# A segment-sum kernel of four graph layers: the picking products stream 256 columns of the split table instead of 192

## The diff under test

The picking product reads four 64-column pieces beginning at the block's first one, so three parts of its block and one piece of the next block. It writes 256 columns; two products fill a bank of PSUM. ScalarE's copy takes the first 192 columns of each product, as four pieces of 192 in place of two of 384.

```diff
         T3 = ZA[:, 0:NB * W3 // 2].bitcast(BF16).rearrange("p (b w) -> p b w", w=W3)
+        T3d = ZA[:, 0:NB * W3 // 2].bitcast(BF16).rearrange("p (b w) -> p b w", w=D)
...
                         for j in range(C):
-                            to = ps[2 + 2 * (u % 2) + j // 2][:, (j % 2) * W3:(j % 2 + 1) * W3]
+                            to = ps[2 + 2 * (u % 2) + j // 2][:, (j % 2) * 4 * D:(j % 2 + 1) * 4 * D]
                             last = nc.tensor.matmul(to, oht(u)[:, j * P:(j + 1) * P],
-                                                    T3[:, bass.ds(blk[0][u], 1), :], start=True, stop=True)
+                                                    T3d[:, bass.ds(blk[0][u] * 3, 4), :], start=True, stop=True)
...
                         nc.scalar.copy(EV[u // 2][:, (u % 2) * C * W3:(u % 2 + 1) * C * W3].rearrange(
-                            "p (h w) -> p h w", h=2),
-                            ps2[1 + u % 2][:].rearrange("p (h w) -> p h w", h=2)[:, :, 0:2 * W3]).then_inc(q["ev"], 1)
+                            "p (j w) -> p j w", j=C),
+                            ps2[1 + u % 2][:].rearrange("p (j w) -> p j w", j=C)[:, :, 0:W3]).then_inc(q["ev"], 1)
```

## The program it belongs to

```python
edge_index = jnp.stack([src, dst])
# layer 0, twice (_sage_conv)
msg = h[src]
summed = jax.ops.segment_sum(msg, dst, num_segments=n_nodes)
cnt = jax.ops.segment_sum(jnp.ones((src.shape[0],), h.dtype), dst, num_segments=n_nodes)
agg = summed / jnp.maximum(cnt, 1.0)[:, None]
return agg @ W_l.T + b + h @ W_r.T
# layer 1, three times (_propagate)
messages = norm[:, None] * x[col]
return jax.ops.segment_sum(messages, row, num_segments=n)
...
x = _layernorm(x + _L0_gnn_ref(...), axis=-1)
x = _layernorm(x + _L1_gnn_ref(edge_index, x), axis=-1)
x = _layernorm(x + _L2_gnn_ref(...), axis=-1)   # attention over edges
x = _layernorm(x + _L3_gnn_ref(...), axis=-1)   # a small network for each edge
```

## The kernel as it stood

| | before |
|---|---|
| time, median of 3 runs | 18231.95 us (18223.07 to 18246.58) |
| profiled execution, its own time / its span | 18205.87 us / 18204.1 us |
| granted TensorE clock, mean of the span | 0.743 |
| busy: PE / DVE / ACT / POOL | 12661.2 / 12053.0 / 6678.4 / 6097.3 us |
| picking products (L928): first and last start | 3843.8 and 10240.7 us |
| DMA: HBM read / written | 1193.57 / 980.15 MB |

### Profiler output for the unedited kernel

How to read it: one execution, slowest core, us unless ns; L and a number is a source line. 1 busy time by engine, 2 the same in 40 slices (tenths; PEclk the granted TensorE clock), 3 DMA queues, 4 the chain that set the end, 5 groups by cost and what they waited for, 6 DMA issues and landing times. The chain is left out here.

```text
span 18204.1 us, 364394 instructions
## 1 busy us (share of the span) xinstructions
PE 12661.2 (70%) x82800; PEld 9431.9 (52%) x82801; DVE 12053.0 (66%) x53426; ACT 6678.4 (37%) x15897; POOL 6097.3 (33%) x6481
## 2 busy tenths in 40 slices
PE   2666665347657547646656656888877888699998
PEld 2555554324543334333333335777767777466665
DVE  6766665445876875787787787888878888622222
ACT  0122221035027016206305303666656666333333
POOL 0466666700730740460470371233312333100000
PEclk9655555566569566657657757999989999799999
DMA  4000002376554556664564564633347333211111
GB/s 182 18 23 23 23 23 72 117 238 252 154 121 185 156 114 257 196 144 153 164 149 147 165 152 138 215 94 94 92 121 228 95 94 92 49 51 48 50 49 45
DMA packets 1294207, 2178.25 MB, mean 120 GB/s; under 512 B 170128, under 2 KB 944976, under 8 KB 1293520
## 3 DMA queue, kind: packets, MB, share of 16 engines
q1 hardware_dynamic: 999888, 1423.12, 23.0%
q0 software_dynamic: 293888, 751.22, 16.9%
HBM read 1193.57 MB, written 980.15 MB: 119 GB/s over the span
## 5 line engine op out<-in xcount | busy, mean ns | idle before, releaser
L994 POOL DMA_INDIRECT work<-msg,gidx x2720 | 2621.5, 964 | 4646.6 <-ACT gidx L983 3913.5
L1060 PE MATMUL ps<-work,za 128*128 128x192 bf16 x10880 | 1847.7, 348 | 1771.0 <-DVE za L1012 1068.7
L941 DVE TENSOR_SCALAR work<-ps,iota_p 128x512 bf16<-128x512 f32 x2720 | 1991.3, 749 | 1159.0 <-PE ps L891 1146.3
L951 ACT CAST work<-ps 128x768 bf16<-128x768 f32 x2720 | 2108.3, 800 | 1215.3 <-PE ps L928 1192.5
L1060 PEld LDWEIGHTS ps<-work,za 128*128 128x128 bf16 x10880 | 1292.4, 132 | 2168.3 <-DVE za L1012 1176.8
L928 PE MATMUL ps<-za,work 128*128 x10880 | 1755.2, 298 | 682.0 <-DVE work L941 652.1
L1012 DVE TENSOR_SCALAR za<-iota,za 128x128 bf16<-128x128 bf16 x10880 | 2143.6, 286 | 25.2 <-ACT za L986 25.2
L928 PEld LDWEIGHTS ps<-za,work 128*128 128x128 bf16 x10880 | 1016.5, 115 | 1721.2 <-issue 1672.6
L555 POOL DMA_INDIRECT rec_a<-work x1568 | 1579.1, 1007 | 826.3 <-DVE work L446 439.0
L1308 POOL DMA_INDIRECT work<-msg,gidx x1088 | 1028.1, 945 | 2109.6 <-ACT gidx L1318 1842.2
L1600 DVE TENSOR_TENSOR za<-iota,loc_b 128x512 f32<-128x512 bf16 x544 | 376.3, 692 | 1775.2 <-PE ps L1683 1774.7
(11 more groups left out here) (264 smaller groups left out, 23875.8 us busy)
## 6 DMA issues: line engine op xcount, KB each, us to landing
msg<-work SPq DMA_DIRECT2D x1360, 384.0 KB, 2.4
work<-oh_kept_b SPq DMA_DIRECT2D x408, 512.0 KB, 3.9
msg<-work SPq DMA_DIRECT2D x544, 264.0 KB, 2.8
za<-oh_kept_a SPq DMA_DIRECT2D x272, 512.0 KB, 3.9
oh_kept_a<-work SPq DMA_DIRECT2D x272, 256.0 KB, 2.5
oh_kept_b<-work SPq DMA_DIRECT2D x272, 256.0 KB, 2.5
work<-msg,gidx POOLq DMA_INDIRECT x3808
rec_a<-nodes SPq DMA_DIRECT2D x68, 576.0 KB, 16.4
```

The costliest lines, as they stand in the source:

```text
L941: nc.vector.tensor_scalar(oht(u), ps[u % 2], iota_p[:], None, ALU.is_equal).then_inc(q["oht"], 1)
L951: nc.scalar.copy(EV[u // 2][:, (u % 2) * C * W3:(u % 2 + 1) * C * W3].rearrange("p (h w) -> p h w", h=2), ps2[1 + u % 2][:].rearrange("p ( ...
L994: pool.indirect_dma_start(M[u][:, k * C * W3:(k + 1) * C * W3], None, msg3[:, :], bass.IndirectOffsetOnAxis(gidx[u][:, k:k + 1], 0)).then_ ...
L1060: last = nc.tensor.matmul(ps[4 + u % 4][:, 0:W3], S[u % 4][:, j * P:(j + 1) * P], m[:, j * W3:(j + 1) * W3], start=(j == 0), stop=(j == C ...
```

## Forecast, written ahead of the run

Picking passes were taken as bound by VectorE at 2.4 GHz and TensorE at 1.2 GHz; about -100 us without keep and near zero with keep gave 18,130 us, range 17,930 to 18,400 us.

## Measured

Change in run time: -0.22%.

| | before | after |
|---|---|---|
| time, median | 18231.95 us (11 runs: 18217.98 to 18246.58) | 18187.36 us (11 runs: 18176.26 to 18200.54) |
| ratio to before | | 0.9978, 95% interval [0.9968, 0.9987] |
| profiled execution, own time / span | 18205.87 / 18204.1 us | 18199.58 / 18197.8 us |
| three passes without keep, first to last copy (L951, L952) | 576.9, 595.5, 595.4 us | 578.9, 577.8, 578.6 us |
| their granted clock | 0.90, 0.83, 0.83 | 0.98, 0.98, 0.98 |

What follows compares the result with a forecast made beforehand.

Steps and rivals of the forecast that it cites:

- That the clock would rise in the passes without the stores: Three picking passes without keep, 1,632 groups: TensorE, some 10 points busier, was expected at the high clock nearly throughout.
- the sum: Picking passes without keep: 8 x 0.87 + 1.2 = 8.2 us for eight groups, 1.02 us each against 1.07 to 1.10.
- the price of the added columns at the high clock: Picking products: 256 more columns a group take 0.11 us at 2.4 GHz, of which 0.02 to 0.03 us on the path.
- run back to back, 4.23 us for five: VectorE's comparisons at 2.4 GHz: no gaps, so a group takes 0.85 us and VectorE is the bound.
- the forecast gain: Three picking passes without keep, 1,632 groups: about -100 us from the high clock.
- near zero: Two picking passes with keep, 1,088 groups: the middle between 150 us gained at high clock and 140 us lost at today's.
- The way to the other side: Picking passes: clock does not rise, low-clock groups pay 0.21 us, others 0.02; about 18,490 us; no chance of its own.

## Looking back

### Why the time fell by 44.6 us and not by 102

**The main cause.** The kernel's five picking passes stream a table through TensorE. In the three that store no one-hot matrices the 64 useless columns a product kept TensorE's clock up: the granted clock went from 0.83 to 0.98, eight groups from 8.80 to 8.53 us on the mean, and the three passes together from 1788 us (second trace of the kernel before) to 1735 us. This is the net of what the clock gave back and what the columns cost. With three products of 512 columns, read by nobody, put into TensorE's standstill at the load of the block numbers, and products, layout and address as before, the clock of these passes was 1.00, the three took 1640 us and the kernel 17901.9 us: so the low clock had cost these passes 149 us. The same filling on top of the change gave 1712 us: so the wider products cost 73 us where there is no clock left to win. Without the filling the change stood at 1735 us, so 23 us of falls were left. 149 less 23 less 73 are the 53 us that these passes gained. That neither the outputs' places nor the form of the copy or of the address brought the gain was shown with all three as in the change but 192 columns a product: the kernel took 18259.6 us, more than before, at a clock of 0.82 to 0.83. With 256 columns it took 18187.4 us.

The page "TensorE: Matmul & The Clock Gate" of the Trainium skill says, in its section "HAM oscillation — how this bites in real kernels", that a kernel whose short bursts of products are cut by waits for DMA, of 3 to 5 us there, falls back to the low clock in every round, and it advises a loop that keeps TensorE busy, or padding. This case's traces agree on the pattern and on padding, and show it with a shorter wait than the page's: with a stall of 1.2 us in every eight groups (an eight, 8.8 us), 56 of the 67 eights of a pass held a fall; with padded products 13 of 67, and with the stall partly filled 1 of 67.

**That the clock would rise in the passes without the stores** was right: forecast was the high clock "nearly throughout", measured 0.98. But the sum priced every eight groups as if at the high clock. In 39 of 201 eights of these passes the clock still fell, and these took about 9.07 us on the mean instead of 8.43: some 25 us that the sum had at nothing.

**The step that failed is the price of the added columns at the high clock.** The prediction put 0.02 to 0.03 us a group on the path, since comparisons "run back to back, 4.23 us for five", and took the rest for slack beside VectorE. They do not run back to back. Two comparisons in a row take 1.41 us, one alone 0.75, so one can start 0.66 us after the other, and five would take about 3.4 us; the other 0.8 us of that very row were waits. TensorE works in order, and the spread that a comparison needs stands behind the picks of an earlier group: picks, spread, comparison and the picks that wait for it form a loop that yields two groups. Before, it took 1.74 us with VectorE idle for 0.33 us; after, 1.86 us with 0.45 us idle. Eight groups without a fall of the clock went from 8.08 to 8.43 us, 0.043 us a group, of which 0.03 us an eight are the address. The prediction had 8.2 us for all eights; measured were 8.43 us for four fifths of them and about 9.07 us for the others, 8.54 us on the mean. Over 204 eights this makes 70 us: about 47 of them because an eight at the high clock takes 8.43 us and not 8.2 (39 for the columns with their address, 0.35 us an eight against a forecast 0.16, the rest for the eight before the change, which takes 8.08 us and not 8.0), and about 25 because of the falls that stayed. That is more than the 57 us that are missing from the forecast gain, since on the other side the kernel before was usually slower in these passes than the trace that the forecast read (1788 us and not 1768, its second pass 595 us and not 577).

**The address had no term in the prediction.** With the table addressed in pieces of 64 columns and nothing else changed, a register instruction of every group took 55 ns instead of 46, and the kernel took 23.6 us more. It is part of the 8.43 us and probably of the eights with a fall; how much of it stays when the products are wider was not measured.

**In the two passes with stores "near zero" was right in size.** After the change they took 3.5 us more each than in the first trace of before and 1.9 us more than in the second, while the clock rose from 0.68 to 0.78: the dearer columns took what the clock gave. The forecast was a compromise between +140 and -150 us and not a reading, so its size is luck. Where the clock was held up by idle columns outside the products, these passes became 97 us shorter each, at 589 us. The change applied to the other three passes alone took 18185.7 us, no different from the whole change, so the whole gain lies in those three.

**The way to the other side**, a clock that does not rise and 18,490 us, did not happen. Its own terms add up to about 18,470 us, and either number lies above the upper end of the stated range, 18,400 us.

Left open: why the clock rises in the passes with stores only to 0.78 under the change and to 0.99 with the filled stall (their stall is 1.6 us long, against 1.2 us, in the kernel before), and how few idle columns would do; neither was tried. It is also open why the address, whose share in undisturbed eights is small, costs 23.6 us.

### What to carry to other kernels

If the trace shows the granted clock falling after a short standstill of TensorE that comes back regularly, give TensorE idle columns where it stands still, not inside the products of the loop: here that was worth 329 us, against 45 us for widened products. Before the time beside an engine is called "slack", divide a merged row of the timeline by its count and compare it with the closest that two of these instructions start anywhere in the trace; if it is more, the engine waits, and the bound may be a loop whose every member counts. And the form of an address that is computed from a register in each group has a cost of its own, to be timed alone.

### What the runs showed of the hardware that was not expected

The mean clock of the whole span misleads. The kernel before had 0.743 in one trace and 0.832 in another, with spans of 18204.1 and 18239.6 us. Most of it comes from one stretch. Over all engines, in the first trace:

```profile
580.00:3800.00 3220.00, 1887.83 (x8871) 1523.72 (x8869) 1957.34 (x6728) 543.79 (x2404) 2097.39 (x2108) 0.50 0.20 54
```

and in the second:

```profile
580.00:3800.00 3220.00, 1886.98 (x8872) 1523.30 (x8870) 1957.86 (x6725) 543.73 (x2404) 2098.57 (x2108) 1.00 0.20 54
```

The recorded clock is 0.50 in one and 1.00 in the other, and TensorE's busy time is 1887 us in both, as is the spacing of its products: those of L528, the most numerous, start 0.21 or 0.29 us apart within a burst in both. So at least one of the two records does not tell the clock that the products ran at. The record of the clock has therefore to be held against the durations of products in the same stretch before anything is read from it; in the picking passes the two agree (0.50 and 0.82 us for four products of 192 columns). Nine nanoseconds of a register instruction, 2,720 times, are 24.5 us in all, and the kernel took 23.6 us more. The nearness of the two numbers is no proof that each of the nine nanoseconds lay on the path: undisturbed, eight groups took only 0.03 us more and not 0.07, the passes with stores took no more at all, and most of the loss came together with a slightly lower clock in the passes without them.
